# Near edge layer 2: messages in two fp32 copies masked by receiver parity, one fp32 one-hot a tile, bias by TensorE

## The diff under test

Each message is written twice by VectorE, once multiplied by 1 where the receiver's row is even and once where it is odd, side by side as 128 fp32 columns; the one-hot of a tile is over pairs of rows (the relative row halved), in fp32. `sums` is then one fp32 matmul a tile. The bias of the messages is a matmul of three bf16 rows that opens the accumulation of `message`. Parities, halved rows and the three rows of the bias are made once by `edge_places`.

```diff
             in_window=sb("in_window", [P, WK]),
-            in_span=sb("in_span", [P, 2, HALF], FP16),
+            in_span=sb("in_span", [P, HALF], FP16),
+            parity=sb("parity", [P, 2, GROUPS, G]),
...
+def edge_places(nc, dve, c, done):
+
+    steps = Steps(dve, done)
+    rel, whole, odd = c["rel_col"][:], c["rel_int"][:, 0], c["rel_int"][:, 1]
+    steps.link(nc.vector.tensor_copy(whole, rel))
+    steps.link(nc.vector.tensor_scalar(odd, whole, 1, None, ALU.bitwise_and))
+    steps.link(nc.vector.tensor_copy(c["parity"][:, 1], odd))
+    steps.mark(nc.vector.tensor_scalar(c["parity"][:, 0], c["parity"][:, 1], -1.0, 1.0, ALU.mult, ALU.add))
+    steps.link(nc.vector.scalar_tensor_tensor(rel, c["parity"][:, 1], -1.0, rel, ALU.mult, ALU.add))
+    steps.mark(nc.vector.tensor_scalar(rel, rel, 0.5, None, ALU.mult))
...
-                steps.mark(nc.gpsimd.iota(in_span_i[:], pattern=[[1, 2], [2, HALF]], base=0, channel_multiplier=0))
+                steps.mark(nc.gpsimd.iota(in_span_i[:], pattern=[[1, HALF]], base=0, channel_multiplier=0))
...
             n0_vector(dve)
+            edge_places(nc, dve, c, c["places_made"])
...
-        self.to_node = bufs("to_node", [P, G, 2, HALF], 2, BF16)
+        self.to_node = bufs("to_node", [P, G, HALF], 2)
...
-        self.msgs, self.left = bufs("msgs", [P, G, D], 2), bufs("left", [P, G, D], 2)
-        self.parts = bufs("parts", [P, 3, G, D], 2, BF16)
+        self.msgs = bufs("msgs", [P, G, 2, D], 2)
...
-    def bias(s, k):
+    def keep(s, k, odd):
         dve.wait_ge(t.mlp_done, count(s, k, 0, ESLOTS))
-        nc.vector.tensor_tensor(t.msgs[s % 2][:], bank[3][:, 0:G * D].rearrange("p (j d) -> p j d", d=D),
-                                c["mb2_row"][:, :].unsqueeze(1).to_broadcast([P, G, D]), ALU.add).then_inc(t.msgs_ready, 1)
-
-    def leave(s, k):
-        dve.wait_ge(t.high_ready, count(s, k, 0, ESLOTS))
-        nc.vector.scalar_tensor_tensor(t.left[s % 2][:], t.msgs[s % 2][:], 1.0, t.parts[s % 2][:, 0], ALU.mult, ALU.subtract).then_inc(t.left_ready, 1)
-
-    def low(s, k):
-        dve.wait_ge(t.mid_ready, count(s, k, 0, ESLOTS))
-        nc.vector.scalar_tensor_tensor(t.parts[s % 2][:, 2], t.left[s % 2][:], 1.0, t.parts[s % 2][:, 1], ALU.mult, ALU.subtract).then_inc(t.low_ready, 1)
+        if has(s, k, 2, ESLOTS):
+            dve.wait_ge(t.summed, 2 * count(s, k, 2, ESLOTS))
+        nc.vector.tensor_tensor(t.msgs[s % 2][:, :, odd, :], bank[3][:, 0:G * D].rearrange("p (j d) -> p j d", d=D),
+                                c["parity"][:, odd, bass.ds(ESLOTS * k + s, 1), :].rearrange("p a j -> p (a j)")
+                                .unsqueeze(2).to_broadcast([P, G, D]), ALU.mult).then_inc(t.msgs_ready, 1)
...
-    rounds_of_blocks(dve, [(-10, place), (-10, of(add, 0)), (-8, bias), (-10, of(add, 1)), (-8, of(to_node, 0)),
-                           (-10, of(add, 2)), (-8, leave), (-10, of(add, 3)), (-8, of(to_node, 2)), (0, ids), (-8, low),
+    rounds_of_blocks(dve, [(-10, place), (-10, of(add, 0)), (-8, of(keep, 0)), (-10, of(add, 1)), (-8, of(keep, 1)),
+                           (-10, of(add, 2)), (-8, of(to_node, 0)), (-10, of(add, 3)), (-8, of(to_node, 2)), (0, ids),
                            (-2, of(to_edge, 0)), (-2, of(to_edge, 1)), (-2, of(to_edge, 2))], ESLOTS, GROUPS)
...
-    def high(s, k):
-        act.wait_ge(t.msgs_ready, count(s, k, 0, ESLOTS))
-        if has(s, k, 2, ESLOTS):
-            act.wait_ge(t.summed, 2 * count(s, k, 2, ESLOTS))
-        nc.scalar.copy(t.parts[s % 2][:, 0], t.msgs[s % 2][:]).then_inc(t.high_ready, 1)
-
-    def mid(s, k):
-        act.wait_ge(t.left_ready, count(s, k, 0, ESLOTS))
-        nc.scalar.copy(t.parts[s % 2][:, 1], t.left[s % 2][:]).then_inc(t.mid_ready, 1)
-
-    rounds_of_blocks(act, [(-6, relu), (-8, high), (-4, copy_ends), (-8, mid)], ESLOTS, GROUPS)
+    rounds_of_blocks(act, [(-6, relu), (-4, copy_ends)], ESLOTS, GROUPS)
 
 
 def near_tensor(nc, pe, c, t):
...
     def message(s, k):
         pe.wait_ge(t.hid_ready, count(s, k, 0, ESLOTS))
         if has(s, k, 1, ESLOTS):
-            pe.wait_ge(t.msgs_ready, count(s, k, 1, ESLOTS))
+            pe.wait_ge(t.msgs_ready, 2 * count(s, k, 1, ESLOTS))
+        nc.tensor.matmul(bank[3][:, 0:G * D].rearrange("p (j d) -> p j d", d=D), c["ones_rows"][:],
+                         c["mb2_parts"][:].unsqueeze(1).to_broadcast([3, G, D]), start=True, stop=False)
         for j in range(G):
             last = nc.tensor.matmul(bank[3][:, j * D:(j + 1) * D], t.hid[s % 2][:, j * P:(j + 1) * P], c["mw2"][:],
-                                    start=True, stop=True)
+                                    start=False, stop=j == G - 1)
         last.then_inc(t.mlp_done, 1)
 
     def sums(s, k):
         pe.wait_ge(t.to_node_ready, G * count(s, k, 0, ESLOTS))
-        pe.wait_ge(t.high_ready, count(s, k, 0, ESLOTS))
-        pe.wait_ge(t.mid_ready, count(s, k, 0, ESLOTS))
-        pe.wait_ge(t.low_ready, count(s, k, 0, ESLOTS))
+        pe.wait_ge(t.msgs_ready, 2 * count(s, k, 0, ESLOTS))
         if has(s, k, 2, ESLOTS):
             pe.wait_ge(t.agg_ready, G * count(s, k, 2, ESLOTS))
         for j in range(G):
             to = bank[4 + 2 * (s % 2) + j // 2]
-            for part in range(3):
-                for odd in range(2):
-                    last = nc.tensor.matmul(to[odd * D:(odd + 1) * D, j % 2 * HALF:(j % 2 + 1) * HALF],
-                                            t.parts[s % 2][:, part, j, :], t.to_node[s % 2][:, j, odd, :],
-                                            start=part == 0, stop=part == 2)
+            last = nc.tensor.matmul(to[:, j % 2 * HALF:(j % 2 + 1) * HALF], t.msgs[s % 2][:, j].rearrange("p i d -> p (i d)"),
+                                    t.to_node[s % 2][:, j, :], start=True, stop=True)
```

More of the change, by code:

```diff
@@ L136, in build @@
             mask_ready=ctx.enter_context(nc.semaphore("mask_ready")),
+            places_made=ctx.enter_context(nc.semaphore("places_made")),
             added=[[ctx.enter_context(nc.semaphore(f"e{layer}_added{s}")) for s in range(ESLOTS)]
@@ L143, in build @@
             in_window=sb("in_window", [P, WK]),
-            in_span=sb("in_span", [P, 2, HALF], FP16),
+            in_span=sb("in_span", [P, HALF], FP16),
+            parity=sb("parity", [P, 2, GROUPS, G]),
+            rel_int=sb("rel_int", [P, 2, GROUPS, G], INT32),
+            mb2_rows=sb("mb2_rows", [3, D]), mb2_left=sb("mb2_left", [3, D]), mb2_low=sb("mb2_low", [3, D]),
+            mb2_high=sb("mb2_high", [3, D], BF16), mb2_mid=sb("mb2_mid", [3, D], BF16),
+            mb2_first=sb("mb2_first", [3, D]), mb2_two=sb("mb2_two", [3, D]), mb2_parts=sb("mb2_parts", [3, D], BF16),
             rel_col=sb("rel_col", [P, GROUPS, G]),
@@ L169, in build @@
         node_phase2(nc, c, tabs, out)
+def edge_places(nc, dve, c, done):
[7 more added lines that the diff above has]
+    steps.mark(nc.vector.tensor_scalar(rel, rel, 0.5, None, ALU.mult))
+    row_of = lambda i: c["ident"][0:3, i:i + 1]
+    steps.link(nc.vector.tensor_copy(c["mb2_high"][:], c["mb2_rows"][:]))
+    steps.link(nc.vector.scalar_tensor_tensor(c["mb2_left"][:], c["mb2_rows"][:], 1.0, c["mb2_high"][:], ALU.mult, ALU.subtract))
+    steps.link(nc.vector.tensor_copy(c["mb2_mid"][:], c["mb2_left"][:]))
+    steps.link(nc.vector.scalar_tensor_tensor(c["mb2_low"][:], c["mb2_left"][:], 1.0, c["mb2_mid"][:], ALU.mult, ALU.subtract))
+    steps.link(nc.vector.tensor_scalar(c["mb2_first"][:], c["mb2_high"][:], row_of(0), None, ALU.mult))
+    steps.link(nc.vector.scalar_tensor_tensor(c["mb2_two"][:], c["mb2_mid"][:], row_of(1), c["mb2_first"][:], ALU.mult, ALU.add))
+    steps.link(nc.vector.scalar_tensor_tensor(c["mb2_parts"][:], c["mb2_low"][:], row_of(2), c["mb2_two"][:], ALU.mult, ALU.add))
 def prepare(nc, c, tabs, src, dst, edge_weight, edge_weight_n2, W, b, deg_coeff, coeff_param,
@@ L186, in prepare @@
         in_window_i = sb("in_window_i", [P, WK], INT32)
-        in_span_i = sb("in_span_i", [P, 2, HALF], INT32)
+        in_span_i = sb("in_span_i", [P, HALF], INT32)
         rel_rows = sb("rel_rows", [P, CHUNKS, P], FP16)
@@ L261, in _ @@
                         (c["mb2_row"][:], row(mb2).to_broadcast([P, D])),
+                        (c["mb2_rows"][:], row(mb2).to_broadcast([3, D])),
                         (c["ub2_row"][:], row(ub2).to_broadcast([P, D]))]
@@ L276, in _ @@
                 nc.scalar.activation(soft[2][:], soft[1][:], ACT.Ln, bias=1.0).then_inc(soft_log, 1)
-                act.wait_ge(mlps_loaded, 10 * 16)
+                act.wait_ge(mlps_loaded, 11 * 16)
             @block.gpsimd
@@ L901, in __init__ @@
         (self.ids_ready, self.to_edge_ready, self.to_node_ready, self.found, self.turned, self.endsT_ready, self.hid_done,
-         self.hid_ready, self.mlp_done, self.msgs_ready, self.high_ready, self.left_ready, self.mid_ready, self.low_ready,
-         self.summed, self.agg_ready, self.waited) = (
```

(4 more changed lines are left out.)

## What the kernel has to compute

```python
h = jnp.maximum(_layernorm(x, axis=-1), 0.0)
idx_i, idx_j = dst, src
msgs = relu(concat([h[idx_i], h[idx_j]], -1) @ mW1 + mb1) @ mW2 + mb2   # 128 -> 128 -> 64
agg = jax.ops.segment_sum(msgs, idx_i, num_segments=50000)
x = x + relu(concat([h, agg], -1) @ uW1 + ub1) @ uW2 + ub2
```

## Where the time went without the edit

| what | value |
|---|---|
| time, median of 3 runs | 2582.36 us |
| the profiled execution's own time | 2563.28 us |
| its span | 2561.5 us |
| TensorE busy | 1723.2 us, 67% |
| VectorE busy | 1549.9 us, 61% |
| ScalarE busy | 848.9 us, 33% |
| GpSimd busy | 1599.2 us, 62% |

### Its profile

The page is one execution under the profiler, slowest core; times in us unless marked ns, Lnnn a source line. Parts: engine busy times, 40 slices in busy tenths (PEclk is TensorE's granted clock), DMA queues, the critical chain, the costliest instruction groups (busy, mean ns, idle before and its releaser), DMA issues. The chain is left out here.

```text
span 2561.5 us, 52835 instructions
## 1 busy us (share of the span) xinstructions
PE 1723.2 (67%) x13575; PEld 1408.5 (55%) x13575; DVE 1549.9 (61%) x5934; ACT 848.9 (33%) x3238; POOL 1599.2 (62%) x1364
## 2 busy tenths in 40 slices
PE   3664766666666666676660038787778777877999
PEld 2444656666656566565650026666656666666444
DVE  6884756666666666566664935554544445456677
ACT  3772323323223232232322722222222222222665
POOL 5884888888888888888887654444444444441333
PEclk9986555555555555555555558887888788788999
DMA  3774544544445445454533753333323323331676
GB/s 116 257 246 135 119 86 84 91 90 86 92 81 94 84 90 92 85 92 82 91 49 90 248 147 92 73 81 72 75 71 80 71 72 72 76 78 29 198 210 188
DMA packets 355054, 273.07 MB, mean 107 GB/s; under 512 B 94672, under 2 KB 298528, under 8 KB 354976
## 3 DMA queue, kind: packets, MB, share of 16 engines
q1 hardware_dynamic: 271530, 233.22, 31.1%
q0 software_dynamic: 81536, 38.61, 14.2%
q10 hardware_dynamic: 1910, 0.37, 0.1%
HBM read 206.69 MB, written 65.34 MB: 106 GB/s over the span
## 5 line engine op out<-in xcount | busy, mean ns | idle before, releaser
L1290 POOL DMA_INDIRECT x<-e_sums,e_to x392 | 628.8, 1604 | 146.1 <-issue 115.1
L934 POOL DMA_INDIRECT e_near_source<-h,e_near_ids x392 | 388.3, 990 | 450.9 <-DVE e_near_ids L947 320.4
L1527 PE MATMUL bank<-e_window,e_onehot 128*128 128x64 f32 x2352 | 526.8, 423 | 167.2 <-DVE e_onehot L1315 132.0
L1527 PEld LDWEIGHTS bank<-e_window,e_onehot 128*128 128x128 f32 x2352 | 509.0, 331 | 186.3 <-issue 126.3
L1044 PE MATMUL bank<-e_near_to_edge,e_near_window 128*64 128x128 f32 x2352 | 219.1, 296 | 255.7 <-DMA e_near_window<-h 149.3
L1265 POOL DMA_INDIRECT e_ends<-wh,e_ids x296 | 289.5, 978 | 101.2 <-issue 100.9
L1575 PE MATMUL bank<-e_parts,e_same 128*128 128x64 bf16 x2940 | 177.5, 241 | 230.7 <-DVE e_parts L1384 129.4
L1044 PEld LDWEIGHTS bank<-e_near_to_edge,e_near_window 128*64 128x64 f32 x2352 | 166.5, 151 | 291.9 <-DVE e_near_to_edge L955 149.4
L1575 PEld LDWEIGHTS bank<-e_parts,e_same 128*128 128x128 bf16 x2940 | 166.5, 131 | 249.2 <-issue 249.2
L1017 ACT ACTIVATE e_near_hid<-bank,mb_col 128x512 f32<-128x512 f32 x98 | 67.3, 687 | 628.4 <-PE bank L1064 379.4
L968 DVE TENSOR_TENSOR e_near_msgs<-bank,mb_row 128x256 f32<-128x256 f32 x98 | 41.3, 421 | 322.9 <-PE bank L1072 209.3
(11 more groups left out here) (173 smaller groups left out, 3301.5 us busy)
## 6 DMA issues: line engine op xcount, KB each, us to landing
e_window<-wh SPq DMA_DIRECT2D x392, 96.0 KB
e_near_window<-h SPq DMA_DIRECT2D x392, 96.0 KB
e_owners<-ends SPq DMA_DIRECT2D x98, 256.0 KB
n_x<-x SPq DMA_DIRECT2D x98, 256.0 KB, 3.1
n_x<-in_x_dram SPq DMA_DIRECT2D x49, 256.0 KB
wh<-n_wh SPq DMA_DIRECT2D x49, 256.0 KB
x<-n_x SPq DMA_DIRECT2D x49, 256.0 KB
e_rel<-rel SPq DMA_DIRECT2D x98, 128.0 KB
```

The source lines that it names most:

```text
L934: pool.indirect_dma_start(out=t.source[s][:, j, :], out_offset=None, in_=tabs["h1"], in_offset=bass.IndirectOffsetOnAxis(ap=t.ids[s][:, j: ...
L1290: pool.indirect_dma_start(out=added_tab, out_offset=bass.IndirectOffsetOnAxis(ap=t.to[s][:, j:j + 1], axis=0), in_=t.sums[s][:, j, :], in_ ...
L1527: last = nc.tensor.matmul(bank[FIND_BANKS[s]][:, j * D:(j + 1) * D], onehot, window, start=w == 0, stop=w == WK - 1)
```

## Expected

TensorE's work plus its stalls were taken to bound the kernel: growth of 0.8 to 1.3 us a group less 0.35 to 0.55 back, net some 0.5 over 98 groups, about 50 us. Forecast 2630 us, 8 times in 10 between 2555 and 2690.

## On the chip

Run time went down by 3.5%.

The changed kernel takes 2488.02 us (median, 2485.26 to 2494.92), the kernel before 2584.57 us beside it: a ratio of 0.9646, with a 95% interval of 0.9605 to 0.9688, so about 91 us less (97 by the medians). The profiled execution's span went from 2561.5 to 2484.8 us.

A forecast was written before the change was run, and what follows sets the result against it.

The forecast's parts named there:

- What bounds the layer: Near edge layer 2: TensorE's work plus its stalls set the end; the removed VectorE passes and ScalarE casts lie off that path.
- The growth of TensorE's work: Near edge layer 2: sums go from 1.5 to 2.1 to 2.6 us a group, bias adds 0.2; growth 0.8 to 1.3.
- The bias matmul's busy time: Messages of near edge layer 2: the added bias matmul, 256 columns, costs TensorE an estimated 0.2 us a group.
- What the stalls give back: TensorE in near edge layer 2: matmul records fall from 68 to 53 a group, giving back 0.35 to 0.55 of 1.7 us.
- The strongest rival: Stalls are instruction supply, wholly caught up during slower, shorter sums: 1.7 less 1.0 us a group, about 2515 us; faster overall 0.24.

## Looking back

### Why the prediction was wrong

**The main cause.** The kernel became faster because TensorE lost less time to stalls that fall into GpSimd's indirect gathers, not because its work shrank. With the gathers replaced by plain transfers the kernel before took 2228.3 us instead of 2578.8, so they cost it 350 us; the changed kernel took 2245.8 instead of 2488.0 (the last number is from another comparison), so they cost it 242 us. The difference of the two costs, 108 us, is what the change took off the stalls; without the gathers it makes the kernel 17.5 us slower; together they are the 91 us. Rows of senders that come too late are no rival: in 650 us of the layer before, 135 of TensorE's 137 us of idle time had no wait that the profile shows, and none was a wait for a transfer.

**What bounds the layer: right in the main.** The prediction said that TensorE's work and its stalls set the end and that the passes of VectorE and ScalarE lie off that path. By themselves they do: without the gather, the kernel before took 2228.3 us with the split's passes and 2227.5 us without them. It missed their second effect: with the gather in place, the kernel before took 2522.9 us with these passes left out and all TensorE instructions kept, 43 us less. In that kernel's trace a run of six to nine gathers one close upon the other cost TensorE 3.4 us of idle time, where it was 4.3. How the passes lengthen the stalls isn't settled. They stand in VectorE's order around the step that releases a gather, so which matmuls a gather falls on moves with them; that is argued from the order of the steps.

**The growth of TensorE's work: right in sign, two to three times too large, and the first of two steps that failed.** Forecast were 0.8 to 1.3 us a group. Without the gathers TensorE's work went from 5.0 to 5.4 us a group, 0.4 more, and the pace from 5.13 to 5.41 us, 0.28 more, as the kernel before still waited a little for plain transfers. The forecast took mean busy times from a stretch in which the clock stood at 0.84 and instructions trickled, drew a line through two shapes, and so put the new sums at 2.1 to 2.6 us a group. They take 1.50 undisturbed (1.9 in the changed kernel as it runs), against 1.18 for the old. The bias matmul's busy time was 0.28 us, where 0.2 was forecast. These busy times overlap with those of neighbouring steps, so they don't add up to the growth of the pace.

**What the stalls give back: the second step that failed.** Two errors stand in it. First the size of the cost: the prediction took TensorE's idle time under "issue", 1.7 us a group. The gather's cost was 8.67 less 5.13 us, 3.5 a group. The other half was hidden in busy time: TensorE was busy 79 us of 100 at 8.67 us a group, 6.9 us, where the same instructions need 5.0 undisturbed. In one such stretch it did 22 matmuls in 8 us, and then ran for 7 us at a granted clock of 0.50. Second the share given back: a fifth to a third of 1.7 us, taken from the count of instructions. It was 8.67 less 5.13 less (7.79 less 5.41), 1.2 us a group.

**The two errors together.** The forecast had a group 0.5 us longer, and it came out 0.88 us shorter. The two steps share this about equally, and both took busy time of a disturbed stretch for work. With the growth put right alone, the forecast would have been 7 to 26 us faster, the right sign at under a third of the size; with the give-back put right alone, between 35 us faster and 15 slower. In the terms of the trace as it runs, the sums and the bias grew by 0.7 us a group and the idle time fell by 0.75. A term that the forecast put at nothing came on top: the busy time of find and turn, which weren't changed, fell by 0.7.

**The strongest rival.** The prediction's own rival had the stalls as a matter of instruction supply, with a slower and shorter stretch of sums letting it catch up, and gave 2515 us. Its sign was right. That its number came near is in part luck: it set 1.7 us given back against 1.0 of growth, where 1.2 and 0.3 were measured. The stalls weren't wholly gone, but had cost twice what it took. It named the stall's symptom and not its source, the gather.

**How the change lessens the stalls: in part shown.** In the kernel before, TensorE first paused after 42 to 48 matmuls in each of 20 runs of six to nine gathers close together, 2.6 to 3.9 us into some 10 us; in the changed kernel it got through 44 to 74, and since these are wider they lasted for 4.0 to 9.8 us. So less of the run is left to stall in: 2.0 us of idle time in each where it was 4.3. This looks like a stock of instructions that is used up, which no run tests by itself. With the changed kernel's sums as two narrow matmuls for each wide one, the same products in 16 instructions more a group, the kernel took 2520.1 us instead of 2488.0 (45 us more by the ratios to the kernel before, as these are two comparisons); at undisturbed pace the sums would account for only 6 of them, 1.54 us a group for 1.48. With the messages of the kernel before cut up likewise, 39 to 45 us of work were saved and only 12 arrived. So the work that an instruction carries counts while a gather runs. But it isn't a fixed price of 3.2 us for each instruction of a group (the whole gain, spread over the 30 matmuls and weight loads a group that the change takes away): that would have made this last kernel 50 us slower, or some 10 with the saved work taken off. Leaving out the split's passes gave 43 us without any change to TensorE's stream. That and the 45 us add up to nearly the 91, but the two parts weren't measured one upon the other, so the 108 us aren't divided between them here.

### What to carry to other kernels

Where an engine's idle time is put down to "issue", look at what the other engines do in just those microseconds: here it was one engine's indirect DMAs during which another went short of instructions. The idle time is then only a part of the cost, as busy time with a low clock and a thin stream of instructions holds the rest; the honest baseline is a run with the suspect taken out. And where instructions come slowly, one wide matmul can beat several narrow ones, even if the narrow ones take no more time when undisturbed. Narrow ones that save enough work, as those of the messages did here, can still win a little.

### What the runs showed of the hardware

While GpSimd issued indirect gathers back to back, TensorE ran on for some 3.5 us and then received mostly one to three matmuls about every 0.7 us, 22 in 8 us, with nothing waited for that the profile shows. In 20 such runs of gathers the first pause came after 42 to 48 matmuls; with wider matmuls, after 44 to 74 and up to 9.8 us in. The DMA engines weren't fuller in the stall, with a busy share of 0.18 against 0.59 just before. With the gathers replaced by plain transfers, the matmuls of the kernel before had 0.6 us of idle time under "issue" in 400 us, at a granted clock of 1.00. That the slow part is the supply of instructions is read from this pattern; why a gather slows it was not tried, neither whether it is the making of its descriptors or their transfers. The Trainium skill's page "Runtime: NRT & Kernel Launch" (section "Instruction fetch mechanics") says that the sequencer fetches its instructions ahead by itself, that this is hidden by the time that issuing takes, and that a taken branch to a target outside the fetched window stalls it. Branches aren't what this trace shows: the stalls stand in the middle of a step and go with another engine's gathers, and the same loop with plain transfers in the gathers' place has the same branches and almost none of them. From 1600 to 2300 us the profile of the kernel before has only four packets on the instruction queues, so whether these stalls are waits for fetched instructions at all is not shown by any run.

Two fp32 matmuls with 64 weight columns each, in the two halves of the partitions, ran side by side: the two of a pair mostly started less than 10 ns apart. For the messages, with 64 moving columns, that paid: undisturbed pairs followed each other every 58 ns, where whole ones came every 112 ns (the trace shows each fp32 matmul as two, and these are counted), so a group took 0.64 us for 1.10. For the sums, with 194 moving columns, it paid nothing: pairs every 164 ns, whole ones every 164, and 1.54 us a group for 1.48.
